# Four buffers for x in the state-only tiles, and states, scores, sums and gates in another order

**Trace summary.** One profiled execution on the slowest core, in us unless ns is written; L12 is line 12 of the kernel. 1 busy time (PEld: TensorE's weight loads), 2 busy tenths in 40 slices (PEclk: granted clock), 3 DMA queues, 4 the chain that ended last, 5 costly groups with the idle time before them and its releaser, 6 DMA issues.

```text
span 835.4 us, 16682 instructions; the slowest of 8 cores (794.0 to 835.4 us)
## 1 busy us (share of the span) xinstructions
PE 678.2 (81%) x4562; PEld 307.5 (37%) x4562; DVE 408.2 (49%) x871; ACT 374.9 (45%) x586; POOL 119.6 (14%) x198
## 2 busy tenths in 40 slices
PE   0499698698789779469988979987897998997666
PEld 0244243243234234124434434443443443443222
DVE  4346424424424414225457545567654455765375
ACT  1256355345346336145565666255345715554110
POOL 2210000000000001003333320133022012220100
PEclk9899989889989979789999989999999999999779
DMA  6978957745655767997998837246563826156013
GB/s 154 230 140 162 209 120 172 145 128 143 160 140 142 160 152 132 180 196 147 182 217 197 180 100 213 71 109 144 131 168 92 215 70 111 46 127 191 13 26 126
DMA packets 157425, 119.87 MB, mean 143 GB/s; under 512 B 120076, under 2 KB 121374, under 8 KB 157328
## 3 DMA queue, kind: packets, MB, share of 16 engines
q1 hardware_dynamic: 146384, 103.19, 50.4%
q0 software_dynamic: 10944, 15.53, 12.5%
HBM read 87.51 MB, written 15.32 MB: 123 GB/s over the span
## 4 chain that ended last, share of the span: by engine, by line
PE 62%; DMA 11%; issue 8%; DVE 7%; SPq 6%; ACT 4%; DVEq 1%; ACTq 0%; POOLq 0%
PE pRG L376 30%; PE pRG L390 11%; DMA s_vt<-s_v 5%; PE pRG L556 5%; PE pRG L523 5%; DMA s_lnxT<-s_lnx 3%; SPq L1750 2%; PE pO L474 1%; PE pG L418 1%; DVE s_Sx L1235 1%; PE pA L439 1%; DMA s_rr<-gsel 1%; PE pO L489 1%; SPq L1759 1%; PE pG L402 1%
## 5 line engine op out<-in xcount | busy, mean ns | idle before, releaser
L376 PE MATMUL pRG<-s_lnxT,s_w 128*128 128x512 bf16 x1408 | 351.0, 396 | 3.4 <-ACT s_v L792 2.8
L376 PEld LDWEIGHTS pRG<-s_lnxT,s_w 128*128 128x128 bf16 x1408 | 134.5, 101 | 165.6 <-issue 29.6
L390 PE MATMUL pRG<-s_pre,s_diag 128*128 128x512 bf16 x608 | 159.9, 386 | 23.7 <-DVE s_pre L1091 19.1
L1091 DVE CAST s_pre<-pRG 128x512 bf16<-128x512 f32 x76 | 52.5, 691 | 195.2 <-PE pRG L376 194.6
L390 PEld LDWEIGHTS pRG<-s_pre,s_diag 128*128 128x128 bf16 x608 | 56.7, 99 | 91.9 <-issue 36.8
L770 ACT CAST s_pre<-pRG 128x512 bf16<-128x512 f32 x76 | 44.5, 586 | 74.9 <-PE pRG L376 74.9
L792 ACT ACTIVATE s_v<-pRG 128x512 bf16<-128x512 f32 x64 | 37.7, 597 | 60.6 <-DMA s_vt<-s_v 31.7
L780 ACT ACTIVATE s_k<-pRG 128x512 bf16<-128x512 f32 x64 | 38.2, 597 | 37.7 <-PE pRG L390 36.9
L1200 DVE TENSOR_TENSOR s_kt<-s_kt,s_ekT 128x512 bf16<-128x512 bf16 x64 | 45.3, 741 | 13.7 <-DMA s_kt<-s_k 13.1
L523 PE MATMUL pRG<-s_wout,s_og 128*128 128x512 bf16 x192 | 48.5, 411 | 4.0 <-DVE s_og L1273 4.0
L556 PE MATMUL pRG<-s_wbig,s_ln2T 128*128 128x512 bf16 x192 | 46.3, 398 | 6.3 <-DVE s_x L1285 3.7
(11 more groups left out here) (130 smaller groups left out, 747.3 us busy)
## 6 DMA issues: line engine op xcount, KB each, us to landing
s_w<-wscr SPq DMA_DIRECT2D x144, 256.0 KB, 3.0
s_xa<-x SPq DMA_DIRECT2D x30, 512.0 KB, 5.6
s_w<-wcat POOLq DMA_DIRECT2D x32, 256.0 KB, 6.0
wscr<-s_w SPq DMA_DIRECT2D x32, 256.0 KB, 5.1
s_x<-x SPq DMA_DIRECT2D x14, 512.0 KB, 5.1
y<-s_x SPq DMA_DIRECT2D x12, 512.0 KB, 3.1
s_eb<-escr POOLq DMA_DIRECT2D x12, 256.0 KB, 5.0
s_wout<-woutd POOLq DMA_DIRECT2D x8, 256.0 KB, 6.9
```

Source lines behind the costliest of these rows:

```text
L376: ins = pe.matmul(ps, wr[i % NW][:, chunk(dc)], lnxT[u % 2][:, dc, :], start=(dc == 0), stop=(dc == 7))
L390: ins = pe.matmul(ps, dg[:, cc, chunk(tap)], pre[:, i % NB, tap:tap + 512], start=(tap == 0), stop=(tap == 3))
L1091: dve.tensor_copy(out=pre[:, i % NB, 3:515], in_=pR[p.bank[(u, cc)]]).then_inc(sem("v_pre"), 1)
```

**Starting point.**

- median of the timed runs: 839.13 us
- profiled execution: time; span of its slowest core (5): 837.15; 835.4 us
- spans of the even cores 0, 2, 4, 6: 794.2, 794.2, 794.0, 796.6 us
- spans of the odd cores 1, 3, 5, 7: 829.5, 835.0, 835.4, 833.1 us
- core 5: PE, DVE, ACT busy: 678.2 (81%), 408.2 (49%), 374.9 us (45%)
- core 5, the five state-only tiles: stretches of: 61, 64, 64, 65, 74 us
- PE busy in these: 51.0, 51.8, 52.3, 53.0, 55.2 us
- granted clock in these, share of full: 0.98, 0.90, 0.93, 0.89, 0.87
- DMA engines busy in these: 0.89, 0.68, 0.60, 0.62, 0.84
- core 5: step of one key chunk (projection to projection): 2.87 us
- core 5: both first key projections of the tile at 233 us: 5.57 us, where a later one takes 1.90

**Task.**

```python
def step(S, inp):                       # one token, all heads
    q_t, k_t, v_t, b_t, g_t = inp
    S = S * exp(g_t)
    S = S + einsum('bhd,bhv->bhdv', k_t, v_t * b_t)
    return S, einsum('bhd,bhdv->bhv', q_t, S)

xn = layernorm(x)
q, k, v = split(silu(conv4(xn @ W_qkv.T)))     # causal, 4 taps, one filter a channel
z, beta, g = xn @ W_z.T, sigmoid(xn @ W_b.T), -exp(A_log) * softplus(xn @ W_a.T + dt_bias)
o = scan(step, l2norm(q) * HD ** -0.5, l2norm(k), v, beta, g)
x = x + (o * rsqrt(mean(o * o) + 1e-6) * silu(z)) @ W_out.T
x = x + ffn(layernorm(x))                      # 1024 x 1024, built from small factors
```

**Change tried.** In the state-only tiles x has four buffers (the two of the residual, `x2`, serve with `xa`) and its norm four (`ln2` with `lnx`), with statistics for four. VectorE takes all four statistics at once, and SyncE turns the next tile's blocks behind values 0 and 2 instead of behind values 0 and 5. States of these tiles run one step later behind their values (the first after projection 4, not 3, of the values), and key transposes go one with each value. In the full periods a pair's state runs ahead of its scores, the sums of squares run behind the period's first projections, and `gates_rhs` moves behind the keys; VectorE and ScalarE follow the new order.

```diff
+    def xhome(self, m):
+        return m % 4 if m // 4 <= self.npre else m % 2
+    def lnhome(self, m):
+        return m % 4 if 1 <= m // 4 <= self.npre else m % 2
...
# tensor_program, keys of a tile
             if u > 0 and late is None:
-                state(u - 1, 5)
+                state(u - 1, 4)
             conv(u, K_)
             if late is not None:
                 decay(late, 6)
+                state(late, 6)
...
# tensor_program, values of a state-only tile
                     conv(u, V_ + i - 1)
-                    state(u, i - 3)
+                    if i > 3:
+                        state(u, i - 4)
...
# tensor_program, periods of a full tile
-                if k >= 2:
-                    sums(u, k - 2)
                 proj(u, V_ + a)
...
+                if k >= 2:
+                    sums(u, k - 2)
                 proj(u, Q_ + a)
+                conv(u, V_ + a)
                 if k > 0:
                     decay(u, a - 2)
-                conv(u, V_ + a)
+                    state(u, a - 2)
...
                     qk(u, a - 2)
-                    state(u, a - 2)
...
+                if k > 0:
+                    attend(u, a - 2)
                 conv(u, V_ + b)
                 if k > 0:
                     qk(u, b - 2)
-                    attend(u, a - 2)
...
# vector_program, keys of a tile
-            if p.own(u):
-                gates_rhs(u)
-            if u > 0 and not p.own(u - 1):
+            if u > 0:
+                kscale(u - 1, 6)
                 kscale(u - 1, 7)
             if late is not None:
-                gate_norm(late, 2)
-                kscale(late, 6)
-                kscale(late, 7)
                 qtil(late, 3)
+                chain(late, 6)
             halo_in(u, K_ + 2)
             kpair(2)
             halo_out(u, K_)
+            if late is not None:
+                gate_norm(late, 2)
...
             if late is not None:
                 gate_z(late, 7)
+            if p.own(u):
+                gates_rhs(u)
...
# scalar_program, keys of a tile
+            pre_copy(u, K_ + 1)
+            if late is not None:
                 decay(late, 6)
-            pre_copy(u, K_ + 1)
-            if late is not None:
                 decay(late, 7)
...
# sync_program, state-only tiles
-                k_turn(u, 0)
-                k_turn(u, 1)
                 for i in range(8):
+                    k_turn(u, i)
                     weights(u, V_ + i)
-                    if i == 1:
-                        x_turn(m)
-                        x_turn(m + 1)
                     if i >= 1:
                         v_turn(u, i - 1)
-                    if i < 5:
-                        k_turn(u, i + 2)
-                    if i == 6:
-                        x_turn(m + 2)
-                        x_turn(m + 3)
+                    if i in (1, 3):
+                        x_turn(m + i - 1)
+                        x_turn(m + i)
```

More of the change, by code:

```diff
@@ L174, in silu, with xprev, xnext, lnprev @@
         return self.dpos[(u, cc)] + 1
+    def xhome(self, m):
+        return m % 4 if m // 4 <= self.npre else m % 2
+    def lnhome(self, m):
+        return m % 4 if 1 <= m // 4 <= self.npre else m % 2
+    def xprev(self, m):
+        return [i for i in range(m) if self.xhome(i) == self.xhome(m)]
+    def xnext(self, m):
+        return next((i for i in range(m + 1, 4 * self.nt) if self.xhome(i) == self.xhome(m)), 4 * self.nt)
+    def lnprev(self, m):
+        return [i for i in range(m) if self.lnhome(i) == self.lnhome(m)]
     def xsem(self, m):
-        return (f"x{m}", 16) if m in (2, 3) else (f"x{m % 2}", 16 if m < 2 else 16 * (m // 2))
+        return (f"x{self.xhome(m)}", 16 * len(self.xprev(m)) + 16)
     def turned(self, m):
-        return ("a_first", m + 1) if m < 4 else (f"xturn{m % 2}", 16 * (m // 2 - 1))
+        if m < 4:
+            return ("a_first", m + 1)
+        return (f"xturn{self.lnhome(m)}", 16 * len([i for i in self.lnprev(m) if i >= 4]) + 16)
     def rstd1(self, m):
-        return 2 * m + 2 if m < 4 else 8 + 2 * (m // 2 - 1)
+        t = m // 4
+        if t == 0:
+            return 2 * m + 2
+        if t <= self.npre:
+            return 8 + 2 * t
+        return 8 + 2 * self.npre + 4 * (t - self.npre - 1) + 2 * (m % 4 // 2 + 1)
 def build_program():
@@ L264, in build_program @@
     rhs32 = sb("s_rhs32", [128, 32], F32)
-    bnA = sb("s_bnA", [128, 2, 16], F32)
+    bnA = sb("s_bnA", [128, 4, 16], F32)
     bnB = sb("s_bnB", [128, 4, 16], F32)
@@ L300, in xrow @@
         return d_x[m * 128:(m + 1) * 128, :]
-    def xbuf(m):
-        return x2[m - 2] if m in (2, 3) else xa[m % 2]
+    xhomes = [xa[0], xa[1], x2[0], x2[1]]
+    lnhomes = [lnx[0], lnx[1], ln2[0], ln2[1]]
     def chunk(c):
@@ L578, in tensor_program @@
             elif u > 0:
-                state(u - 1, 6)
+                state(u - 1, 5)
             proj(u, K_ + 3)
@@ L584, in tensor_program @@
                 qk(late, 6)
-                state(late, 6)
             elif u > 0:
-                state(u - 1, 7)
+                state(u - 1, 6)
             proj(u, K_ + 4)
@@ L590, in tensor_program @@
                 unfold(0)
+            if late is not None:
+                attend(late, 6)
             conv(u, K_ + 3)
@@ L594, in tensor_program @@
                 qk(late, 7)
-                attend(late, 6)
+            elif u > 0:
+                state(u - 1, 7)
             proj(u, K_ + 5)
@@ L598, in tensor_program @@
                 unfold(1)
+            if late is not None:
+                state(late, 7)
             conv(u, K_ + 4)
             ksum(u, 2)
-            if late is not None:
-                state(late, 7)
             proj(u, K_ + 6)
@@ L605, in tensor_program @@
                 unfold(2)
+            if late is not None:
+                attend(late, 7)
             conv(u, K_ + 5)
             ksum(u, 3)
-            if late is not None:
-                attend(late, 7)
             proj(u, K_ + 7)
@@ L614, in tensor_program @@
             ksum(u, 4)
+            if late is not None:
+                sums(late, 3)
             conv(u, K_ + 7)
             ksum(u, 5)
-            if late is not None:
-                sums(late, 3)
             if not p.own(u):
@@ L685, in tensor_program @@
                     ffn(late, 2 * k - 4)
-                proj(u, Z_ + b)
                 if k > 0:
                     state(u, b - 2)
+                proj(u, Z_ + b)
                 conv(u, Q_ + b)
@@ L738, in ln1_rstd @@
                 return
[L739 to L744, removed]
+            n = 1 if m < 4 else 4 if m // 4 <= NPRE else 2
+            act.wait_ge(sem("v_stat"), 2 * (m + n))
+            rstd(bnA[:, m % 4:m % 4 + n, :], "a_rstd", p.rstd1(m) - 2)
         def ln2_rstd(u, c):
@@ L898, in scalar_program @@
         ln1_rstd(1)
+        first_copy(0)
+        first_copy(1)
         ln1_rstd(2)
-        first_copy(0)
         ln1_rstd(3)
-        first_copy(1)
         first_copy(2)
@@ L912, in scalar_program @@
                 norms(late, 2)
-                decay(late, 6)
             pre_copy(u, K_ + 1)
             if late is not None:
+                decay(late, 6)
                 decay(late, 7)
@@ L929, in scalar_program @@
             silu_k(u, 4)
+            if late is not None:
+                square(late, 7)
             silu_k(u, 5)
             if late is not None:
-                square(late, 7)
                 q_squares(late, 3)
@@ L956, in scalar_program @@
                 silu_v(u, 4)
-                ln1_rstd(m + 2)
                 silu_v(u, 5)
@@ L968, in scalar_program @@
                     norms(u, k - 2)
-                if k > 0:
-                    decay(u, a - 2)
+                if k in (1, 2):
+                    ln1_rstd(m + 2 * k - 2)
+                    if late is not None:
+                        ln2_rstd(late, 2 * k - 2)
                 pre_copy(u, Q_ + a)
@@ L974, in scalar_program @@
                 if k > 0:
+                    decay(u, a - 2)
                     decay(u, b - 2)
[L976 to L979, removed]
                 silu_v(u, a)
@@ L982, in scalar_program @@
                 silu_q(u, a)
-                if k > 0:
-                    q_squares(u, k - 1)
                 pre_copy(u, Q_ + b)
@@ L987, in scalar_program @@
                     unfold(7)
+                if k > 0:
+                    square(u, a - 2)
                 silu_v(u, b)
                 if k > 0:
-                    square(u, a - 2)
+                    q_squares(u, k - 1)
                 silu_z(u, b)
@@ L1015, in ln1_stats @@
                 return
-            bn = bnA[:, m % 2, :]
+            bn = bnA[:, m % 4, :]
             dve.wait_ge(sem(p.xsem(m)[0]), p.xsem(m)[1])
[L1018 to L1021, removed]
+            if m >= 4:
+                dve.wait_ge(sem("v_norm"), m - 3)
+            dve.bn_stats(out=bn[:, 0:6], in_=xhomes[p.xhome(m)][:, 0:512])
```

(78 more changed lines are left out.)

**Effect.** Faster: a run takes 3.5% less time than it did.

The changed kernel takes 809.4 and 810.4 us, 0.9651 of the time before (95% interval 0.9628 to 0.9674), about 29 us less. Two further runs, in which the cores of one die showed a lower clock, are left out of this ratio. The profiled execution took 809.41 us, and the span of its slowest core, now core 7, is 807.7 us. The even cores took 794 to 797 us and now take 761 to 772; the odd ones took 830 to 835 us and now take 802 to 808.

A forecast was written before the change was run, and what follows sets the result against it. SyncE's queue was to bind the state-only tiles. Odd cores 835 - 48 - 13 = 774, even 794 - 25 = 769; with 2 us from span to time and a little contention, 779 us, 8 in 10 between 756 and 806.

The forecast's parts named there:

- The wait for turned x goes: State-only tiles, odd cores: with four buffers x is turned before value 4, so TensorE's 28.2 us wait should go.
- The 9 us counted for them: State-only tiles: some 9 us of slow key projections behind the x wait should go too.
- A state-only tile takes 52 to 54 us: Odd cores: each state-only tile was to take 52 to 54 us instead of 64.
- The sum: State-only tile: 35 us of SyncE's queue for values, 21 us of keys, some overlap at both ends, no x wait.
- The values' states one step later cover half of their wait: State-only tiles: states 2.87 us later cover about half of the 4 to 5 us values waited in a middle tile.
- The first and the last state-only tile give less than the middle ones: Odd cores: these two, with DMA engines busy 0.89 and 0.84, gain less; all five together about 48 us.
- The full tiles' order: Full tiles: fewer waits for key copies, the state's copy and squares; 25 us gained on even cores, 13 on odd.

**Why the direction was right and the size was not.**

The prediction was 779 us, between 756 and 806; 810 us was measured. It put 48 us of gain into the five state-only tiles of the odd cores (keys and values only) and 13 us into their full tiles. The full tiles gave what was forecast. The state-only tiles gave 17 us, and the 31 us that they lack are the shortfall.

**The wait for turned x goes: right.** It was 28.2 us on core 5 and no such wait is left. The slow key projections behind it went in good part: the first two of a tile took 5.0 us together on the mean of the odd cores (4.1 to 5.7), take 4.1 after, and 3.6 where nothing slows them. The 9 us counted for them rested on one tile with 5.57, near the top. But the saving did not stay saved. The wait of TensorE for turned values, 32.2 us before, is 49.0 us after on the same core, and a projection behind it takes 3.6 us instead of 1.9, at a granted clock of 0.50.

**A state-only tile takes 52 to 54 us: wrong, and this is the step that failed.** The sum set 35 us of queue for the values and 21 us for the keys, less 2 to 4 us of overlap; a middle tile takes 61.3 us. The values were sized well: from the first value projection to the next gates a middle tile takes 35.0 us on the mean of the odd cores. The other two terms failed:

- *The keys take 26.3 us, not 21.* They took 26.9 before the change as well. Eight steps of 2.87 us are 23 by themselves; the gates (1.8 us), four states left over (0.3 each) and the slow first projections come on top. Only with the states one step earlier again was this part shorter, 24.6 us, and there the values' part was longer, 38.2.
- *There is no overlap.* On core 7 the queue stood idle for 4 us before value 0, whose SiLU was not done, and then issued without a gap until the next tile had begun.

**What the sum left out is the order in the queue, and it decides the overlap.** Both pairs of x turns now stand among the first four values, where before one pair stood ahead of value 0 and the other behind value 5. The first pair thus left the place where the queue idles for a place where value 1 has to wait behind it. With that pair alone put back ahead of value 0, all else as changed, a middle tile took 58.2 us, its value part 31.7, and the kernel 795.8 us, 0.9469 of the time before: 15 us less than the changed kernel for moving two lines. With the x turns of two tiles left out altogether, those tiles took 56.2 us. So the place of the x turns in SyncE's one queue is shown to cost half of the 31 us: the wait moved from x to the values. The other half fits the keys' 5.3 us in each of three middle tiles, which is read from the traces and not tested.

**The values' states one step later cover half of their wait: right in the wait, smaller in the time.** It counted half of 4 to 5 us in a middle tile. With the states one step earlier again, the wait for values there is 10.3 us instead of 7.9, but the tile is only 1.5 us longer. The whole kernel was 0.5 of a point slower, about 4 us, less than the scatter of the first tile.

**The first and the last state-only tile give less than the middle ones: wrong.** The first fell by 5.2 us and the last by 3.3, a middle one by 2.8. In the last, TensorE waits 15.7 us at once on core 7, while GpSimd loads the output weights: an x load and a key turn there hold SyncE's queue for 4.9 and 5.0 us, against 0.6 and 1.3 in the tile before. That the output weights cause this was read from the trace and not tested alone.

**The full tiles' order: right.** Some 25 us were put on the even cores and 13 on the odd ones. The even cores fell by 22 to 34 us; on the odd cores the first own tile and all behind it fell by 12 us. On core 4 the waits for the keys' copies, the state's copy and the squares went from 63.5 to 23.5 us; the core fell by only 22 us, since other waits grew (7.4 us for ScalarE's SiLU of the keys and 6.6 us for VectorE's scaled keys), as the prediction allowed.

**Not foreseen: the start of the odd cores.** Their first tile is 5.2 us shorter, and 7.6 us with the full tiles' order alone. Before, its first convolution waited 7.0 us for VectorE, which itself waited 11.1 us for a constant of the feed-forward weights' factors; the change moves these factors behind the second pair of keys. Part of the wait only moved: on core 7 TensorE later waits 4.1 us for the factors. This gain is not steady: over all runs with the new start, the first tile took 67 to 74 us on cores where that later wait was at most 1.5 us, and 74 to 84, on most as long as before, where it was 5 us or more. The prediction did not count it, so what it adds to the gain is luck. It was not run alone.

**The main cause of the measured gain** is the order of the full tiles together with the start, and not the four buffers. With this order alone, the state-only tiles left as they were, the kernel took 819 us where the one before took 842, 0.9739: 2.6 of the 3.5 points. The part that was to bring 48 us brings about 7.

**What to carry to other kernels.**

When a transfer is moved earlier in a queue that issues in order, ask what then stands behind it and whether the queue was idle where it stood before; a wait that vanishes from one row of the profile often comes back in another. Fill the queue's idle time ahead of an item that waits for compute with items that are ready: here that gave 15 us, where the added buffers had given about 7. A stage's length is best read from its first to its last instruction in the trace, not added up from its repeated step: the keys' part was 26.9 us in the trace before and stood in the sum with 21.

**What the runs showed that was not expected.**

Taking issues off the queue made it worse: with eight weight reloads a tile on GpSimd's queue the value transposes landed after 4.8 us instead of 3.2, the reloads themselves after 4.9 instead of 2.9, and the kernel was 0.9 of a point slower, though the DMA engines were as busy as before. A DMA of 256 bytes held SyncE's queue for about 0.37 us, nearly as long as one of 256 KB (0.41 us); a transpose of a 128x512 tile held it for 1.17 us.
